# Graph network, count matrix: the ring of one-hots holds four units of 16 visits, and the loops of VectorE and TensorE take 64 visits a turn

**Profile.** How to read it: one execution, slowest core, us unless ns; L and a number is a source line. 1 busy time by engine, 2 the same in 40 slices (tenths; PEclk the granted TensorE clock), 3 DMA queues, 4 the chain that set the end, 5 groups by cost and what they waited for, 6 DMA issues and landing times. The chain is left out here.

```text
span 4782.4 us, 94157 instructions
## 1 busy us (share of the span) xinstructions
PE 3820.3 (80%) x26748; PEld 2828.4 (59%) x26749; DVE 3577.3 (75%) x4995; ACT 1543.6 (32%) x2987; POOL 2698.0 (56%) x2304
## 2 busy tenths in 40 slices
PE   5775555454999688888888888888886359999999
PEld 3444443343999355555555555555554359988888
DVE  4516888988887899999999999999997689940000
ACT  3472344463113101223334444455553421120000
POOL 4430068603996777777777777777774458830000
PEclk9897665566999799999999999999997579999999
DMA  7684565243664544555555666666665446678887
GB/s 197 192 251 118 130 243 186 123 171 152 229 228 156 149 110 118 146 149 152 168 166 178 182 189 190 200 200 203 203 203 180 153 148 230 237 254 290 306 290 260
DMA packets 594218, 912.44 MB, mean 191 GB/s; under 512 B 107140, under 2 KB 519187, under 8 KB 574862
## 3 DMA queue, kind: packets, MB, share of 16 engines
q1 hardware_dynamic: 412752, 521.23, 32.8%
q10 hardware_dynamic: 117359, 250.68, 14.5%
q0 software_dynamic: 63984, 139.16, 12.0%
HBM read 608.73 MB, written 311.95 MB: 193 GB/s over the span
## 5 line engine op out<-in xcount | busy, mean ns | idle before, releaser
L1806 POOL DMA_INDIRECT at_qg<-q_d,at_slot x1616 | 1603.0, 992 | 540.4 <-issue 489.8
L1016 PE MATMUL bw_ps<-bw_mov,bw_sta 128*128 128x392 bf16 x7056 | 1599.9, 351 | 34.2 <-issue 9.3
L1016 PEld LDWEIGHTS bw_ps<-bw_mov,bw_sta 128*128 128x128 bf16 x7056 | 644.6, 102 | 386.0 <-issue 125.2
L2110 PE MATMUL at_psk<-at_kp,at_hot 128*128 x4848 | 604.8, 234 | 228.7 <-DVE at_qg L2185 181.7
L2110 PEld LDWEIGHTS at_psk<-at_kp,at_hot 128*128 128x128 bf16 x4848 | 438.9, 102 | 554.5 <-issue 347.2
L918 PE MATMUL ba_ps<-ba_mov,ba_sta 128*128 128x196 bf16 x2368 | 385.7, 335 | 329.9 <-issue 122.2
L999 DVE TENSOR_TENSOR bw_sta<-bw_raw,kw 128x1024 bf16<-128x1024 bf16 x882 | 563.9, 692 | 0.0
L918 PEld LDWEIGHTS ba_ps<-ba_mov,ba_sta 128*128 128x128 bf16 x2368 | 294.3, 124 | 421.3 <-issue 377.8
L843 DVE TENSOR_TENSOR bw_mov<-bw_ps,lo 128x3136 bf16<-128x3136 f16 x294 | 523.9, 1782 | 14.0 <-PE bw_ps L1016 12.9
L1596 PE MATMUL at_p3t<-tile,room 128*128 128x256 f32 (+1 forms) x2450 | 525.6, 376 | 4.6 <-ACT room L1179 4.6
L1596 PEld LDWEIGHTS at_p3t<-tile,room 128*128 128x128 f32 x2450 | 458.3, 191 | 65.2 <-issue 4.8
(11 more groups left out here) (555 smaller groups left out, 5166.4 us busy)
## 6 DMA issues: line engine op xcount, KB each, us to landing
tile<-adw_d SPq DMA_DIRECT2D x23, 6272.0 KB, 18.7
adw_d<-xall ACTq DMA_DIRECT2D x65, 1568.0 KB
adj_d<-ba_stage ACTq DMA_DIRECT2D x50, 1568.0 KB, 5.2
l0raw<-adj_d SPq DMA_DIRECT2D x50, 1568.0 KB, 6.6
tile<-adj_d SPq DMA_DIRECT2D x50, 1568.0 KB, 6.5
adw_d<-bw_stage ACTq DMA_DIRECT2D x33, 1568.0 KB
at_rel<-rel_d SPq DMA_DIRECT2D x101, 512.0 KB
et_attr<-in_edge_attr SPq DMA_DIRECT2D x48, 1024.0 KB
```

The source lines that it names most:

```text
L1016: ins = pe.matmul(self.ps[:, bass.DynSlice(place, WCOL)], self.sta[:, k, u // 2, :, u % 2], self.mov[:, u // 2, :, u % 2], start=False, st ...
L1806: pool.indirect_dma_start(out=self.rows[:, ring, b, :], out_offset=None, in_=self.q_d[:, :], in_offset=bass.IndirectOffsetOnAxis(ap=self.s ...
L2110: ins = pe.matmul(ps_k[:, at:at + KW], hot[:, par, sum(ROUNDS[:r]) + u, :], kp[:].rearrange("p j k n -> p (j k n)")[:, bass.DynSlice(place ...
```

**Timings so far.**

| what | value |
|---|---|
| median of 3 runs | 4794.54 us (4790.52 to 4798.63) |
| the profiled execution's own time | 4784.78 us |
| its span | 4782.4 us |
| first and last start of the matmuls on line 918 | 405.4 and 1107.7 us |
| 395 to 800 us: units of the 148 that TensorE ran | 89 (1,428 matmuls) |
| 800 to 900 us: VectorE busy, GpSimd busy | 100.00 us, 96.71 us |
| 900 to 1,108 us: units of the 148 that TensorE ran | 45 (724 matmuls) |
| 395 to 1,140 us: busy PE, DVE, ACT, POOL | 385.69, 633.47, 327.36, 269.08 us |

**Computes.**

```python
def _L0_gnn_ref(feature, edge_src, edge_dst, W1, b1, W2, b2):
    msgs = feature[edge_src]
    neigh = jax.ops.segment_sum(msgs, edge_dst, num_segments=N_NODES)
    h = (1.0 + EPS) * feature + neigh
    h = jax.nn.relu(h @ W1 + b1)
    return h @ W2 + b2
...
edge_index = jnp.stack([src, dst])
h = jnp.maximum(_layernorm(x, axis=-1), 0.0)
x = x + _L0_gnn_ref(h, src, dst, L0_gnn_W1, L0_gnn_b1, L0_gnn_W2, L0_gnn_b2)
...
```

**Modification.** The ring of `ba_mov` and `ba_sta` holds four units instead of two (64 visits instead of 32), and both loops run four units in a turn, 37 turns instead of 74. The three small tiles `ba_row`, `ba_hi` and `ba_packed` keep two places, taken in turn. The values of `needed` are loaded at the start of a turn as before, now eight of them instead of four; the 16 places of a unit are loaded unit by unit as before. `evict` is untouched but for the constant `HOTS` in its wait.

```diff
 UNIT = 2 * UV
-HOTS = 2 * UNIT
+RING = 4
+HOTS = RING * UNIT
...
         u, visits = slice(par * UV, (par + 1) * UV), bass.DynSlice(t, UNIT)
-        row, hi, packed = self.row_hot[:, par, :, :, :], self.hi_hot[:, par, :, :, :], self.packed[:, par, :, :, :]
+        row, hi, packed = (x[:, par % 2, :, :, :] for x in (self.row_hot, self.hi_hot, self.packed))
...
         with nc.vector.Fori(0, NVISV // HOTS) as i:
-            for par in range(2):
+            for par in range(RING):
                 b.hots(i * HOTS + par * UNIT, par)
         with nc.tensor.Fori(0, NVISV // HOTS) as i:
             needed = b.needed(i)
-            for par in range(2):
-                b.visits(i * HOTS + par * UNIT, 2 * i + par, par, needed)
+            for par in range(RING):
+                b.visits(i * HOTS + par * UNIT, RING * i + par, par, needed)
```

**Estimate beforehand.** The prediction took TensorE's sequencer to bound the stage from 405 to 1,108 us. Cheaper turns save 60 us, ScalarE holds back some 10 us, and later stages only move forward: 4794 - 50 = 4744 us, between 4712 and 4800.

**After the run.** The kernel now needs 0.6% less time.

The median of 3 runs fell from 4794.54 to 4763.19 us (4757.60 to 4765.58): a ratio of 0.994, 95% interval 0.9924 to 0.9956. That is 31 us saved. The profiled execution took 4765.58 us, its span is 4763.8 us, and TensorE's line is now line 919. The times in the traces place the saving in the stage of the change: from the first matmul of the counts to the first load of the finished counts by the next stage it took 718.3 us before (405.5 to 1123.8) and takes 690.0 us (408.7 to 1098.8). The spans of the two traces lie only 18.6 us apart (4782.4 and 4763.8 us), because the rest of the one execution traced after took 9.7 us longer; so the traces place the saving, and the medians give its size.

What follows compares the result with a forecast made beforehand.

Steps and rivals of the forecast that it cites:

- TensorE's sequencer sets the pace: Stage from 405 to 1,108 us: TensorE's sequencer is the limit; VectorE, at 3.58 us a unit, is not behind.
- The size of a turn: TensorE's loop: a turn costs about 2.2 us over its units, from intervals of 3.46 and 5.67 us.
- 0.45 us a unit, 60 us: Saving from turns of four units, 4.05 us a unit against 4.4 to 4.6, on some 133 units.
- loading eight values instead of four adds little: Start of TensorE's turn: loading eight values of `needed` instead of four should add little; no size given.
- fit into: TensorE's unit: its 16 places fit into the 3.46 us of a unit with 2.12 us of matmuls.
- Nothing is won: In the 100 us from 800 us, VectorE is busy all the time beside GpSimd, so no saving there.
- a help over the turn: Ring of four units: the deeper ring lets VectorE run ahead over the turn; no separate size given.
- ScalarE holds back some 10 us at the end: End of the stage, short windows: ScalarE, 327 us busy, is near the new pace and holds back some 10 us.
- The way to a slower kernel: TensorE's turn: code fetch causes the pause, longer body costs 6.4 us; 66 us lost, 4860 us; slower chance 0.13.

**Why the saving was two thirds of the forecast.**

**Main cause.** The change saved 31 us (4794.5 to 4763.2 us) where 50 us were forecast, in two halves. Half the turns of TensorE's loop are gone: with the longer loops alone, the ring kept at two units, the kernel took 4779.75 us, 15 us less. The deeper ring, on top of the longer loops, brought the rest: 16.6 us by the medians, and in the traces 13 us, 7.5 us because VectorE was two units further ahead when GpSimd's other work (`Gate`) slowed it, and about 6 us because VectorE finished its last unit earlier and its closing statistics no longer held up the end of the stage. In the traces the stage gives 28 us, 718.3 us before and 690.0 us after; what is missing to 31 us is less than the runs of one kernel differ by (4790.5 to 4798.6 us before).

**That TensorE's sequencer sets the pace, and not VectorE, held.** The units lie 3.46 us apart within a turn in both kernels, and the longer loop raised the pace. VectorE's 3.58 us a unit stayed below the 4.3 us that TensorE took outside the stretch beside GpSimd.

**The size of a turn was the step that failed.** The prediction read 2.2 us a turn from one pair of intervals between units, 3.46 us inside and 5.67 us over the turn, and so forecast 0.45 us a unit, 60 us. That turn had fallen into a store of a finished block, issued at 968.06 us. At its start TensorE's sequencer loads registers, the four values of `needed` for the turn (line 906 of the kernel before) and the 16 places of its first unit (line 902):

```profile
L906 PEldq TENSOR_LOAD <-ba_needed x1: 922/922/922, 970.3 to 970.3; - x1
...
L902 PEldq TENSOR_LOAD <-ba_wreg x1: 1866/1866/1866, 971.4 to 971.4; - x1
```

These loads took 0.92 and 1.87 us, against 0.34 and 1.11 us in quiet, and the 1.3 us more are just what 5.67 us lie over the 4.35 us of a quiet turn. With the stores cut to 64 KB each in both kernels, no two units lay over 5 us apart outside the stretch beside GpSimd; a turn of two then costs 0.9 us, one of four about 1.15 us, since it loads eight values in 0.59 us instead of four in 0.34 us. So four units gain 2 x 0.9 - 1.15 = 0.65 us, or 0.16 us a unit, a third of the forecast; with the stores 0.13 us a unit was measured (4.43 to 4.30 us with the longer loops alone), as the register loads were held up some 7 us more in all. Most of what the prediction took for turns was register loads held up by stores: with the stores cut, the stretch of matmuls fell from 702.5 to 640.1 us in the kernel before.

**That loading eight values instead of four adds little** held against the 2.2 us at which the turn was put, at 0.26 us a turn; against the 0.65 us that four units gain it is much. That the 16 places "fit into" a unit hid that they are 1.11 us of its 3.46 us.

**"Nothing is won" in the 100 us beside GpSimd was wrong.** VectorE is busy all the time there, but it starts with more in hand: 332 matmuls ran in the 130 us of `Gate` instead of 294 (301 with the longer loops alone). The prediction counted the ring as a help over the turn, where it isn't needed, and neither here nor at the end of the stage, where VectorE's last 18 us of other work hang behind its last unit. That gave back 13 of the 45 us that the turn was overrated by.

**That ScalarE holds back some 10 us at the end** could not be told apart. TensorE's waits for cleared slots fell from 89.9 to 57.6 us with the change, so no added hold shows; what the pace would be without them was not measured.

**The way to a slower kernel, fetching the loop's code, did not come up.** Between 430 and 1,085 us the kernel after moved three packets of instructions, 0.02 MB in all, and the kernel before moved as many from 430 to 1,100 us; the longer body brought no fetch that the trace shows. The line is the same in both:

```profile
q14 instruction: 3, 0.02, 0.0%
```

The Trainium skill, page "Runtime: NRT & Kernel Launch", section "Instruction fetch mechanics", says that a taken branch whose target lies outside the window of fetched pages forces a fetch before execution goes on; this trace doesn't contradict it, but shows no such fetch and a turn of about 1 us.

What stays open: the ring of four with the short loop was not tried, so the ring's 13 us hold beside the longer loop. VectorE's loop was not lengthened apart from TensorE's. The stage's times come from one traced execution of each kernel. That the loads can be got off TensorE's path was not tried either.

**What to carry to other kernels.**

Before a pause at a loop's turn is priced, look at the sequencer's own instructions by source line: "issue" can be a register load. Take the price of a turn from a stretch in which nothing else moves, and compare several turns; a single pair of intervals may hold a neighbour's transfer. A deeper ring is worth what the slow engine can save up for a stretch in which it is slowed, and for work that hangs behind its last piece, even where the mean pace is set by another engine.

**What the runs showed of the hardware.**

A load of registers from SBUF stops TensorE's sequencer, since none of its other instructions ran during one: 16 values took 1.10 us, 8 took 0.59 us and 4 took 0.33 us, about 0.065 us for each further value. The Trainium skill, page "Runtime: NRT & Kernel Launch", section "Instruction fetch mechanics", gives about 200 ns a register for a TENSOR_LOAD. From SBUF a third of it was measured here. While a store of 1,568 KB ran, the load of 16 values took up to 3.82 us in the kernel after (2.96 us where the DMA engines were busy for 0.98 of the time), although the two share no data; with the stores cut to 64 KB the longest took 1.49 us. The loop's turn itself, the branch and the load of `needed` together, took 0.9 us with four values to load and 1.15 us with eight.
